# Pairwise dot products: transposing 32x32 blocks on VectorE and storing 496 pairs from 128 partitions

**Trace summary.** How to read it: one execution, slowest core, us unless ns; L and a number is a source line. 1 busy time by engine, 2 the same in 40 slices (tenths; PEclk the granted TensorE clock), 3 DMA queues, 4 the chain that set the end, 5 groups by cost and what they waited for, 6 DMA issues and landing times.

```text
span 718.9 us, 36129 instructions
## 1 busy us (share of the span) xinstructions
PE 543.4 (76%) x16384; PEld 534.5 (74%) x16384; DVE 482.9 (67%) x1016; ACT 405.6 (56%) x1017; POOL 0.2 (0%) x4
## 2 busy tenths in 40 slices
PE   5669987887787787677877876976777778777784
PEld 5669977887787787677877876976777778777784
DVE  3458976676666686575875776766856657668664
ACT  3447765565555565564665565655646546556554
POOL 0000000000000000000000000000000000000000
PEclk9889998999999999998999899999999999999998
DMA  9999999999999999999999999999999999999996
GB/s 385 419 425 423 428 436 428 432 432 427 432 432 427 431 432 430 432 432 428 433 429 432 432 431 434 430 427 434 430 431 432 434 428 429 433 431 430 431 422 238
DMA packets 17682, 304.81 MB, mean 424 GB/s; under 512 B 3456, under 2 KB 3456, under 8 KB 4096
## 3 DMA queue, kind: packets, MB, share of 16 engines
q1 hardware_dynamic: 17088, 303.54, 98.8%
q10 hardware_dynamic: 576, 1.05, 0.4%
HBM read 268.44 MB, written 36.14 MB: 424 GB/s over the span
## 4 chain that ended last, share of the span: by engine, by line
DMA 69%; PE 26%; issue 2%; DVE 1%; SPq 0%; DVEq 0%
DMA x<-later_x 69%; PE gram L104 26%; DVE packed L131 1%; DVE packed L133 0%; SPq L190 0%; DVEq L70 0%; DVE whole L131 0%; DVEq L138 0%
## 5 line engine op out<-in xcount | busy, mean ns | idle before, releaser
L104 PE MATMUL gram<-x 128*64 128x64 f32 x16384 | 543.4, 233 | 166.3 <-DMA x<-later_x 141.8
L104 PEld LDWEIGHTS gram<-x 128*64 128x64 f32 x16384 | 534.5, 149 | 175.1 <-issue 123.7
L131 DVE COPY packed<-gram 32x512 f32<-32x512 f32 x504 | 343.3, 681 | 227.0 <-PE gram L104 166.9
L131 ACT COPY packed<-gram 32x512 f32<-32x512 f32 x504 | 291.2, 578 | 302.2 <-PE gram L104 241.8
L133 DVE COPY packed<-gram 32x192 f32<-32x192 f32 x504 | 170.1, 338 | 0.0
L133 ACT COPY packed<-gram 32x192 f32<-32x192 f32 x504 | 154.4, 306 | 0.0
L131 DVE COPY whole<-gram 32x512 f32<-32x512 f32 x8 | 5.4, 681 | 1.3 <-PE gram L104 1.2
L131 ACT COPY whole<-gram 32x512 f32<-32x512 f32 x8 | 4.6, 578 | 2.4 <-PE gram L104 2.4
L131 ACT ACT_TABLE_LOAD x1 | 1.3, 1283 | 0.8 <-PEq L249 0.8
L249 POOL MEMSET const-bfloat16-1.0<- 128x1 bf16 x1 | 0.1, 103 | 0.0
L249 POOL MEMSET const-uint8-127<- 128x1 uint8 x1 | 0.1, 102 | 0.0
## 6 DMA issues: line engine op xcount, KB each, us to landing
x<-later_x SPq DMA_DIRECT2D x82, 3072.0 KB, 26.2
dots<-packed SPq DMA_DIRECT2D x52, 342.0 KB, 23.7
dots<-packed SPq DMA_DIRECT2D x52, 270.0 KB, 26.7
x<-later_x SPq DMA_DIRECT2D x6, 1024.0 KB, 25.1
x<-first_x SPq DMA_DIRECT2D x4, 1024.0 KB, 7.8
whole_dots<-whole ACTq DMA_DIRECT2D x4, 256.0 KB, 8.6
dots<-packed SPq DMA_DIRECT2D x4, 228.0 KB, 16.2
dots<-packed SPq DMA_DIRECT2D x4, 180.0 KB, 16.6
```

Source lines behind the costliest of these rows:

```text
L104: last = nc.tensor.matmul(own, x[:, b, cols], x[:, b, cols], start=True, stop=True)
L131: done = copy(to[:, 0:FOURS, :, :], dots)
```

**Starting point.**

| | before |
|---|---|
| measured time, median of 3 | 720.49 us |
| the profiled execution's own time | 720.71 us |
| its span in the trace | 718.9 us |
| TensorE matmul, busy | 543.4 us (76%) |
| VectorE, busy | 482.9 us (67%) |
| ScalarE, busy | 405.6 us (56%) |
| DMA, mean rate over the span | 424 GB/s |
| granted TensorE clock, share of full speed | 0.919 |

**Reference program.**

```python
B, N, D = x.shape                          # 16384, 32, 128
dot = jnp.einsum('bnd,bmd->bnm', x, x)
iu, ju = jnp.triu_indices(N, k=1)
return dot[:, iu, ju]                      # (16384, 496)
```

**Modification.** A unit is 32 tiles now, there are 128 units, and `gram` has 2 slots. VectorE alone reads PSUM: for each of the two members of a pair of samples it transposes 32x32 blocks, the 32 rows (one feature) by the 32 tiles, once for each of 32 other features. After it a partition holds one sample's 32x32 products, in `turned`, of which there is one buffer for each member. ScalarE copies 31 runs of 16 products out of it, which hold every pair once, into `packed`. A group is 14 units, stored by one DMA from 128 partitions; the last 2 units have a store of their own. Loads are 2 of the larger units (4 MB), 64 of them in a ring of four, the last one in four parts; there are no small first loads. The matmuls are the same.

```diff
-TILES_PER_UNIT = 16
+TILES_PER_UNIT = 32
-SLOTS = 4
+SLOTS = 2
+RUNS = FEATS - 1
+RUN = FEATS // 2
+DIAGONAL = FEATS + 1
-UNITS_PER_LOAD = 3
+UNITS_PER_LOAD = 2
-UNITS_PER_GROUP = 18
+UNITS_PER_GROUP = 14
...
+        turned = ctx.enter_context(nc.sbuf_tensor("turned", [PARTITIONS, MEMBERS, SQUARE_DOTS], fp32))
+        packed = ctx.enter_context(nc.sbuf_tensor("packed", [PARTITIONS, PACKS, UNITS_PER_GROUP, PAIRS], fp32))
...
         @block.tensor
-                for n in range(COPIERS):
-                    pe.wait_ge(copied[n], units + 1)
+                pe.wait_ge(squares_turned, (turn * PE_TURN + b * UNITS_PER_LOAD + unit + 1) * MEMBERS)
...
         @block.vector
         def _(dve):
-            copy_all(dve, nc.vector.tensor_copy, 0)
+            dve.sem_inc(squares_turned, SLOTS * MEMBERS)
+            with dve.Fori(0, UNITS // SLOTS) as turn:
+                for slot in range(SLOTS):
+                    dve.wait_ge(dots_ready, turn * SLOTS + slot + 1)
+                    for m in range(MEMBERS):
+
+                        dve.wait_ge(pairs_packed, (turn * SLOTS + slot) * MEMBERS + m + 1)
+                        squares = gram[:, slot, :].rearrange("p (t m j) -> p m j t", m=MEMBERS, j=FEATS)[:, m]
+                        rows = turned[:, m, :].rearrange("p (j i) -> p j i", i=FEATS)
+                        nc.vector.transpose(rows, squares).then_inc(squares_turned, 1)
...
         @block.scalar
         def _(act):
-            copy_all(act, nc.scalar.copy, 1, store_whole)
+            def pack(units, place):
+                for m in range(MEMBERS):
+                    act.wait_ge(squares_turned, (units + SLOTS) * MEMBERS + m + 1)
+                    for s in range(m, SAMPLES_PER_TILE, MEMBERS):
+                        rows = slice(s * FEATS, (s + 1) * FEATS)
+                        after = turned[rows, m, 1:1 + RUNS * DIAGONAL].rearrange("p (j c) -> p j c", c=DIAGONAL)
+                        to = place(rows).rearrange("p (j c) -> p j c", c=RUN)
+                        done = nc.scalar.copy(to, after[:, :, 0:RUN])
+                    done.then_inc(pairs_packed, 1)
...
         @block.sync
+            def store(group):
+                wait_packed((group + 1) * UNITS_PER_GROUP)
+                buffer = group % PACKS
+                sp.dma_start(out[group], packed[:, buffer, :, :].rearrange("p n c -> p (n c)")).then_inc(stored[buffer], 16)
...
             for n in range(LOADS):
-                read = SINGLES + (n - LOAD_RING + 1) * UNITS_PER_LOAD
+                read = (n - LOAD_RING + 1) * UNITS_PER_LOAD
                 if read > 0:
                     sp.wait_ge(dots_ready, read)
...
+                if read - UNITS_PER_LOAD >= (group + 1) * UNITS_PER_GROUP:
+                    store(group)
+                    group += 1
+            store(GROUPS - 1)
+            wait_packed(UNITS)
+            sp.dma_start(last_out, last[:, :, :].rearrange("p n c -> p (n c)")).then_inc(last_stored, 16)
```

More of the change, by code:

```diff
@@ L95, in _, with dots @@
         def _(pe):
-            def dots(b, units):
-                for n in range(COPIERS):
-                    pe.wait_ge(copied[n], units + 1)
+            def dots(b, unit, turn):
+                slot = unit % SLOTS
+                pe.wait_ge(squares_turned, (turn * PE_TURN + b * UNITS_PER_LOAD + unit + 1) * MEMBERS)
                 for t in range(TILES_PER_UNIT):
+                    part, other = divmod(unit * TILES_PER_UNIT + t, TILES_PER_PART)
+                    if b == LOAD_RING - 1 and part > 0 and other == 0:
+                        pe.wait_ge(later_loaded[part - 1], turn * 16 + 16)
@@ L101, in dots @@
                     for half in range(TILE_COLS // PAIR_COLS):
[L102 to L168, removed]
@@ L170, in wait_copied @@
-        def wait_copied(eng, units):
-            for n in range(COPIERS):
-                eng.wait_ge(copied[n], units + SLOTS)
+                        first = unit * UNIT_COLS + t * TILE_COLS + half * PAIR_COLS
+                        cols = slice(first, first + PAIR_COLS)
+                        own = gram[half * PAIR_COLS:(half + 1) * PAIR_COLS, slot, t * PAIR_COLS:(t + 1) * PAIR_COLS]
+                        done = nc.tensor.matmul(own, x[:, b, cols], x[:, b, cols], start=True, stop=True)
@@ L175, in _ @@
+                done.then_inc(dots_ready, 1)
+            with pe.Fori(0, LOADS // LOAD_RING) as turn:
+                for b in range(LOAD_RING):
+                    pe.wait_ge(x_loaded[b], turn * 16 + 16)
+                    for unit in range(UNITS_PER_LOAD):
+                        dots(b, unit, turn)
         @block.vector
         def _(dve):
-            copy_all(dve, nc.vector.tensor_copy, 0)
+            dve.sem_inc(squares_turned, SLOTS * MEMBERS)
[7 more added lines that the diff above has]
+                        nc.vector.transpose(rows, squares).then_inc(squares_turned, 1)
@@ L179, in _ @@
         @block.scalar
         def _(act):
-            def store_whole(n):
-                wait_copied(act, UNITS - WHOLE_UNITS + n + 1)
-                act.dma_start(whole_out[n], whole[:, n, :, :]).then_inc(whole_stored[n], 16)
-            copy_all(act, nc.scalar.copy, 1, store_whole)
+            def pack(units, place):
[7 more added lines that the diff above has]
+                    done.then_inc(pairs_packed, 1)
@@ new lines, in pack_group @@
+            def pack_group(units, buffer):
+                for n in range(UNITS_PER_GROUP):
+                    pack(units + n, lambda rows: packed[rows, buffer, n, :])
+            act.sem_inc(pairs_packed, MEMBERS)
+            with act.Fori(0, GROUP_TURNS) as turn:
+                for buffer in range(PACKS):
+                    act.wait_ge(stored[buffer], turn * 16 + 16)
+                    pack_group(turn * GROUP_TURN + buffer * UNITS_PER_GROUP, buffer)
+            act.wait_ge(stored[0], GROUP_TURNS * 16 + 16)
@@ L187, in _ @@
+            pack_group(GROUP_TURNS * GROUP_TURN, 0)
+            for n in range(LAST_UNITS):
+                pack(UNITS - LAST_UNITS + n, lambda rows: last[rows, n, :])
         @block.sync
         def _(sp):
[L189 to L196, removed]
@@ L198, in store, with wait_packed @@
-            def store(first, tiles, buffer, q):
-                size = ROWS * WINDOWS[q] * tiles
-                to = out[bass.ds(first * TILE_SIZE + ROWS * sum(WINDOWS[:q]) * tiles, size)]
-                windows = packed[q:PARTITIONS:FOURS, buffer, (SHARED * q + 1) * tiles:(SHARED * q + 1 + WINDOWS[q]) * tiles]
-                sp.dma_start(to.rearrange("(p c) -> p c", p=ROWS), windows).then_inc(stored[buffer], 16)
-            for u in range(SINGLES):
-                load_single(u)
+            def wait_packed(units):
+                sp.wait_ge(pairs_packed, (units + 1) * MEMBERS)
@@ L206, in _ @@
+            def store(group):
+                wait_packed((group + 1) * UNITS_PER_GROUP)
+                buffer = group % PACKS
+                sp.dma_start(out[group], packed[:, buffer, :, :].rearrange("p n c -> p (n c)")).then_inc(stored[buffer], 16)
+            for b in range(PACKS):
+                sp.sem_inc(stored[b], 16)
+            group = 0
             for n in range(LOADS):
-                read = SINGLES + (n - LOAD_RING + 1) * UNITS_PER_LOAD
+                b = n % LOAD_RING
+                read = (n - LOAD_RING + 1) * UNITS_PER_LOAD
@@ L210, in _ @@
                 if read > 0:
                     sp.wait_ge(dots_ready, read)
-                part = n % LOAD_RING
-                if n < LOADS - PARTED_LOADS:
-                    load(n, slice(0, UNITS_PER_LOAD), x_loaded[part])
-                    for later in later_loaded.get(part, []):
-                        sp.sem_inc(later, 16)
-                else:
-                    for u in range(UNITS_PER_LOAD):
-                        load(n, slice(u, u + 1), later_loaded[part][u - 1] if u else x_loaded[part])
@@ L221, in _ @@
-                group, other = divmod(read - 1 - FIRST_UNITS, UNITS_PER_GROUP)
-                if group >= 0:
-                    if other == 0:
-                        wait_copied(sp, FIRST_UNITS + group * UNITS_PER_GROUP)
-                    behind = other // UNITS_PER_LOAD * STORES_PER_LOAD
-                    for q in ORDER[behind:behind + STORES_PER_LOAD]:
-                        if group == 0:
-                            store(0, FIRST_TILES, 1, q)
-                        else:
-                            store(FIRST_TILES + (group - 1) * TILES_PER_GROUP, TILES_PER_GROUP, (group - 1) % PACKS, q)
@@ L231, in _ @@
-            wait_copied(sp, LAST_START)
-            for q in ORDER:
-                store((LAST_START - UNITS_PER_GROUP) * TILES_PER_UNIT, TILES_PER_GROUP, 0, q)
-            wait_copied(sp, LAST_START + LAST_UNITS)
-            for q in ORDER:
-                store(LAST_START * TILES_PER_UNIT, LAST_TILES, 1, q)
-            sp.wait_ge(stored[1], (GROUP_TURNS + 2) * FOURS * 16)
```

(63 more changed lines are left out.)

61 lines of the change are left out of this document (19 added, 42 removed).

**Outcome.** The kernel now needs 19.6% more time.

The changed kernel takes 860.94 us, the median of 5 runs (859.5 to 862.81), against 720.02 us before (719.86 to 720.74): ratio 1.1957, 95% interval 1.1938 to 1.1976. The forecast was 711 us. The profiled execution's span is 859.2 us.

A forecast was written before the change was run, and what follows sets the result against it. The prediction took the DMA engines as the bound: 300.9 MB at 431 GB/s is 698 us, plus about 12 us of ends, a span near 710 us, and 1 to 2 us more measured; 711 us, 8 times in 10 between 704 and 720.

The forecast's parts named there:

- The DMA engines bound this kernel: Whole run: loads and stores set the time, 300.9 MB at 431 GB/s or 698 us, plus the ends; other engines idle for data.
- TensorE's matmuls are unchanged: TensorE, each unit: matmuls take 4.2 us as before, below the unit's 5.5 us of DMA.
- The bytes: DMA traffic: stores fall from 36.14 MB to 32.5 MB, loads stay; 8 to 9 us off the path.
- The terms of VectorE and ScalarE: Each unit: VectorE's transposes 2.5 us (1.2 us each), ScalarE's four copies some 2.3 us, all below 5.5 us of DMA.
- The way to be slower that the forecast named: VectorE: transposes beyond 2.7 us each become the bound; at 3.4 us, kernel some 890 us; slower overall given 0.13.
- The ends: Start and end of the run: about 12 us beyond streaming, as before; last large store issued 2 to 4 us after last load.

**Why the prediction was wrong.**

**The main cause.** The kernel got slower because TensorE's loop body grew from 12 units of 128 instructions (64 matmul and 64 weight load records) to 8 units of 256, and no longer stayed in TensorE's instruction memory. It was fetched again in each of 16 turns: 158 instruction packets in place of 8, and 268.2 us in which TensorE waited for instructions. With the changed kernel's ring of loads cut from four to three, which makes the body six units and leaves transposes, slots and load sizes alone, the time was 722.09 us and the packets 8. With that same kernel's loop merely written three rounds long it was 813.35 us. The kernel before, with nothing but its own loop written three times as long, took 838.64 us in place of 720.25.

**"The DMA engines bound this kernel", so the time is bytes over rate.** True of the kernel before, and the step that failed for the changed one: it put the time that TensorE waits for its own instructions at nothing, without a reason. The forecast compared each engine's busy time for a unit with its DMA time: TensorE 4.2 us against 5.5. In the changed kernel TensorE's busy time for a unit is 564.2 / 128 = 4.4 us, but its stops under "issue" (idle time that no load and no other engine ended; here, waiting for instructions) add 268.2 / 128 = 2.1 us; 6.5 us is more than 5.5, and TensorE became the bound, with the DMA engines at 359 GB/s from 60 to 800 us. The smaller part of the miss is the busy time itself, 564.2 us in place of 543.4, at a mean granted clock of 0.876 in place of 0.919; what lowered the clock was not tried. "TensorE's matmuls are unchanged" was said of their count; the loop around them had changed, and the diff showed it: a ring of 8 units in the body, each twice as long, in place of 12.

**The bytes.** The forecast had the stores fall to 32.5 MB and the middle of the run stay at 431 GB/s. Right: 32.51 MB were written, and with the body of six units the stretch from 300 to 500 us went at 432 GB/s.

**The terms of VectorE and ScalarE.** Right. A transpose took 1228 ns (forecast 1.2 us), four copies on ScalarE 2.5 us (forecast 2.3). The way to be slower that the forecast named, a transpose that costs several copies, did not occur.

**The ends.** The forecast put 12 us beyond streaming, as before. Too small, as far as the ring of three shows it. With that ring, 301.1 MB at 431 GB/s are 698.6 us of the 720.1 us span: 21.5 us lie outside streaming, 9.5 more than forecast, and that is more than the 8.6 us that the bytes saved. The DMA part of that kernel's trace from 680 to 720 us, in slices of 1 us, then the timeline there:

```profile
GB/s 393 295 426 492 492 188 213 360 467 385 426 426 434 426 401 434 238 66 25 25 33 25 25 25 8 16 0 444 444 444 417 444 417 433 417 123 425 44 28 0
```
```profile
695.09 15.15 PE L95 MATMUL gram<-x 128*64 128x64 f32 x512 [2.66 <-DMA x<-x_cols]
...
704.20 2.57 ACT L130 COPY packed<-turned 32x496 f32<-32x496 f32 x4 [1.17 <-DVE turned L119]
...
706.79 0.34 SPq L155 DMA_DIRECT2D dots<-packed  x1
```

The second-last load lands only at 695 us, and by 697 nearly all of the loads' bytes have been moved; four units of matmuls then start, the second of them is packed at 706.8 us, and only then can the last 3.6 MB store go. The DMA engines lie nearly idle for 10 us. The forecast let the store follow the last load by 2 to 4 us. Counted from the last bytes it does: they trickle at some 25 GB/s and land between 703.5 and 704.8 us (the last load's four parts are issued from 685.0 to 686.3 us, and the slowest takes 18.5). Counted from the end of the full stream, at 697, it doesn't. A gap of 2 to 4 us would need the second-last load to land several us before the stream ends, with its work done in between; here it landed 2 us before. By windows, that kernel's last 36 us lose (431 - 281) / 431 x 18 + (431 - 231) / 431 x 18 = 14.6 us against the rate of the middle, where the kernel before lost 8.4 us from 684 us on, by the same sum. How much of this the shorter ring adds, whose last load waits longer for its buffer, was not tried, so whether this term was mis-sized for the change itself, and what the change would bring with four buffers and a short body, stay open.

**What to carry to other kernels.**

Count the instructions of a loop body as a resource, like SBUF: when a diff changes a tile, a ring or an unroll factor, multiply out the body of each engine, weight loads included, and look at the instruction queue's packets in the page before. If the packets grow with the turns and the idle time stands under "issue", shorten the body before touching anything else; here that was worth 139 us. An engine's busy time is only the floor of its time for a unit: its stops come on top. And a forecast of bytes over rate must also sum the last loads and stores with the work between them.

**What the runs showed of the hardware that was not expected.**

- A body of 6 units, 1536 matmul and weight load instructions, was kept over 21 turns (8 instruction packets in the whole run); one of 8 units, 2048 and the waits, was fetched again each turn (158 packets in 16 turns). The edge lies between them and was not narrowed further. The Trainium skill, "Runtime: NRT & Kernel Launch", section "Instruction fetch mechanics", gives TensorE 128 KiB, 2048 instructions, refilled in 16 KiB blocks. The trace agrees: 2.59 MB / 158 = 16.4 KB a packet, and a body of 2048 instructions with its waits, just over that size, was not kept.
- Fetching ahead did not hide the whole fetch while the DMA engines were busy. From 60 to 800 us, 140 packets came, one in 5.3 us, while 128 matmul records take 3.95 us. With the loads cut to an eighth, the stops after the first turn were 3.7 to 5.0 us at each jump back, and 25.1 us in all inside turns, nearly all beside a store. The same section of the Trainium skill calls the cost of crossing a block "mostly hidden"; with whole loads these runs differ: a body too long for TensorE's instruction memory cost 91, 118 and 139 us in three pairs of kernels, jumps included.
- Instruction packets are 1.3% of the DMA engines' time, and yet made the kernel 20% slower: what counts is when each arrives, not the bytes. The same 158 packets left 268.2 us of idle time beside whole loads and 95.1 us beside loads of an eighth.
